# Light work beside the first experts in rounds without second experts, second DRAM tables for group 1, first scores in the attention

## The edit

m0 of the groups 0, 1 and 2 now takes the light work of its round beside it. During m0 of group 0 run: q of group 1, the routing of group 1, e and the opening of q of group 2. During m0 of group 1: the combination of group 0, e and the opening of q of group 3, and the attention front of group 0. During m0 of group 2: the attention tail of group 0 and the front of group 1. What is left of q (three parts of four) opens the next round. Group 1 of the first experts uses the tables XE[1] and YE[1], so its scatter need not wait for the loads of group 0. The first scores of the attention of groups 0 and 1 stand at slot 0 of their attention, no longer beside m0. The routing r1 of group 0 moves from beside m0 to beside the attention of round 2. GpSimd and the queue engine follow in order. The rounds from 3 on keep their order. The ScalarE part is like that of VectorE and is left out below, as are new functions that only number the layer norms and updates in the new order. The first piece of the diff is of the tables and of VectorE:

```diff
 
+        def rows_of(p, g):
+
+            return XE[1] if isinstance(g, int) and (p, g) == (0, 1) else XE[p]
+
+        def results_of(p, g):
+
...
                     pace(q)
                     pool.indirect_dma_start(
-                        XE[p], bass.IndirectOffsetOnAxis(ap=sidx[tab][:, k, t:t + 1], axis=0), rows[:, t, :], None,
...
+        FILL = (-1, 0, 1)
...
-                return "m0" if R.r is not None or R.i < NG else "attention" if R.i == NG else "round before"
+                return ("attention" if R.r is None and R.i in (2, NG) else
+                        "m0" if R.r is not None or R.i < NG else "round before")
...
+        def opening(R):
+
+            return R.r is None and R.i in (1, 2)
+
+        def both(R):
+
+            return R.r is None and R.i == 2
...
+                if R.has(-1) and not opening(R):
+                    b.put(*zip(FIRST_SCORES, first(R)))
...
+            left = []
...
+            def fill(R, ch):
...
+                if R.i == -1:
+                    b.put((0, lambda: dve.wait_ge(S["a_ones"], ONES)),
+                          (0, lambda: hold(dve, S["x_done"], NG + R.update("e", 2) + 1)))
...
+                    b.put(*zip((0, 0, 0), lq_), *zip((0, 2, 3, 4), qq))
...
+                    b.put((5, lambda: hold(dve, S["x_done"], NG + R.update("q", 2) + 1)),
+                          *zip((5, 5, 6), lr), *zip((11, 13, 14, 15, 17, 17, 18, 18), rt))
+                    le, ee, lq2, qq2 = gates(2, 3, R)
+                    b.put(*zip((8, 8, 9), le), *zip((15, 16, 18, 19), ee),
+                          (19, lambda: hold(dve, S["x_done"], NG + R.update("e", 3) + 1)),
+                          *zip((19, 19, 20), lq2), (22, qq2[0]))
+                    left[:] = qq2[1:]
+                if R.i == 0:
+                    cc = combine_dve(dve, 0, 0, R.run(SUMS, "c0"))
...
+                    b.put(*zip((3, 3, 4), le), *zip((8, 8, 9, 9), cc),
+                          (10, lambda: hold(dve, S["x_done"], NG + R.update("c0", 0) + 1)),
+                          *zip((10, 10, 11), la), *zip((13, 14, 16, 17), ee),
+                          (18, lambda: afront_dve(dve, 0, Chain(dve, S["a_ch"], 0))),
+                          (18, lambda: hold(dve, S["x_done"], NG + R.update("e", 3) + 1)),
+                          *zip((18, 18, 19), lq3), (21, qq3[0]))
+                    left[:] = qq3[1:]
+                if R.i == 1:
+                    ta = atail_dve(dve, 0, 0, ch)
+                    la = ln_dve(dve, L_MAIN + R.norm("a", 0), 1)
+                    b.put((2, ta[6]), *zip((4, 4, 5, 5, 7, 9), ta),
+                          (3, lambda: hold(dve, S["x_done"], NG + R.update("c0", 0) + 1)), *zip((3, 4, 6), la),
+                          (15, lambda: afront_dve(dve, 1, Chain(dve, S["a_ch"], A_CH))))
...
+                b = Beside()
+                if R.i in (0, 1):
+                    b.put(*((0, part) for part in left))
+                if opening(R):
+                    b.put(*((0, part) for part in first(R)))
+                if R.i != 0:
+                    lights(R, b)
+                if R.has(0) and R.i != 0:
...
+
+                if R.i in FILL:
+                    if R.i == -1:
+                        parts = ln_dve(dve, L_MAIN + R.norm("e", 2), 1) + tuple(e_dve(dve, 1, 1))
+                        for part in parts:
+                            part()
+                    experts_dve(dve, R.after().heavy("m0", 0), fill(R, ch))
+                    return
```

TensorE:

```diff
                 n = R.g(-1) if R.has(-1) else None
-                b = lights(R) if R.i != 0 else Beside()
+                b = Beside()
+                if R.i in (0, 1):
+                    b.put(*((0, part) for part in left))
+                if opening(R):
+                    b.put((0, lambda: pe.wait_ge(S["x_done"], NG + UPDATE_ORDER.index(("q", 3)) + 1)),
+                          *((0, part) for part in attend_pe(pe, n, None)))
+                if R.i != 0:
...
+
+                if n is not None:
+                    pe.wait_ge(S["a_osb"], 4 * NC * (n + 1))
+                if R.i in FILL:
+                    if R.i == -1:
+                        for part in list(e_turn_pe(pe, L_MAIN + R.norm("e", 2), 1)) + list(e_pe(pe, 1)):
+                            part()
+                    experts_pe(pe, [(0, R.after().heavy("m0", 0), fill(R))], R.g(1))
+                    return
```

GpSimd and the queue engine:

```diff
+                if R.i == 0:
+                    e_pool(pool, 2)
                 if R.has(1):
-                    s0 = scatter_pool(pool, 0, R.g(1), R.run(EXPERTS, "m0") if R.has(0) else None, paces["s0"])
+                    s0 = scatter_pool(pool, 0, R.g(1), R.run(EXPERTS, "m0") if R.has(0) and R.i != 0 else None,
+                                      paces["s0"])
                     s0[0]()
                     if n1 is None:
...
-                if R.has(2):
+                    e_pool(pool, 3)
+                if R.has(2) and R.i not in (0, 1):
...
+                N = R.after()
+                n0 = N.heavy("m0", 0)
+                if R.i == 1:
+                    b.put((NC - 1, lambda: experts_open_sp(sp, 0, 2, n0, 0, w)))
                 attend_sp(sp, R.g(-1) if R.has(-1) else None, b)
+                if R.i in FILL:
+                    b = Beside()
+                    if R.i == 1:
+                        b.put((3, lambda: atail_sp(sp, 0)))
+                    else:
+                        experts_open_sp(sp, 0, N.g(0), n0, 0, w)
+                    experts_sp(sp, 0, n0, b, 0, w)
+                    if R.i == 0:
+                        sp.wait_ge(S["a_ones"], ONES)
+                    if R.has(0):
+                        for part in afront_parts(sp, R.g(0)):
+                            part()
+                    return
```

More of the change, by code:

```diff
@@ L693, in free @@
             pass
+        def rows_of(p, g):
+            return XE[1] if isinstance(g, int) and (p, g) == (0, 1) else XE[p]
+        def results_of(p, g):
+            return YE[1] if isinstance(g, int) and (p, g) == (0, 1) else YE[p]
         def scatter_pool(pool, p, g, before, pace=free):
@@ L709, in some @@
                     pool.indirect_dma_start(
-                        XE[p], bass.IndirectOffsetOnAxis(ap=sidx[tab][:, k, t:t + 1], axis=0), rows[:, t, :], None,
+                        rows_of(p, g), bass.IndirectOffsetOnAxis(ap=sidx[tab][:, k, t:t + 1], axis=0), rows[:, t, :], None,
                         bounds_check=E * CAP - 1, oob_is_err=False).then_inc(S["m_scatter%d" % p], 16)
@@ L1743, in build, with order @@
         FIRST, LOOP, LAST = -2, 3, NG + 2
+        def order(head, seq):
+            out = list(head)
+            for j in range(2, LAST + 1):
+                out += [(name, j + d) for name, d in seq if 0 <= j + d < NG]
+            return out
+        NORM_ORDER = order((("e", 0), ("q", 0), ("r0", 0), ("e", 1), ("q", 1), ("r0", 1), ("e", 2), ("q", 2),
+                            ("e", 3), ("a", 0), ("q", 3), ("r0", 2), ("a", 1)), NORMS)
+        UPDATE_ORDER = order((("e", 0), ("q", 0), ("e", 1), ("q", 1), ("e", 2), ("q", 2), ("c0", 0), ("e", 3),
+                              ("q", 3), ("c0", 1), ("a", 0)), UPDATES)
         class Round:
@@ L1762, in run, with norm, update @@
                         n += 0 <= j + d < NG
+            def norm(self, name, d):
+                n = NORM_ORDER.index((name, self.i + d))
+                return n if self.r is None else self.r * len(NORMS) + n
+            def update(self, name, d):
+                n = UPDATE_ORDER.index((name, self.i + d))
+                return n if self.r is None else self.r * len(UPDATES) + n
             def heavy(self, kind, d):
@@ L1844, in heavy, with first @@
                     b.put(*r1(R))
[L1845 to L1849, removed]
+                if R.has(-1) and not opening(R):
+                    b.put(*zip(FIRST_SCORES, first(R)))
+                return b
+            def first(R):
+                n = R.g(-1)
+                return attend_dve(dve, n, Chain(dve, S["a_ch"], n * A_CH + 2), None)
@@ L1868, in one @@
                     ge = R.g(2)
-                    le = ln_dve(dve, L_MAIN + R.run(NORMS, "e"), ge)
-                    lq_ = ln_dve(dve, L_MAIN + R.run(NORMS, "q"), ge)
+                    le = ln_dve(dve, L_MAIN + R.norm("e", 2), ge)
+                    lq_ = ln_dve(dve, L_MAIN + R.norm("q", 2), ge)
                     ee = e_dve(dve, ge, ge)
-                    qq = q_dve(dve, NG + ge, ge, L_MAIN + R.run(NORMS, "q"), xn2, ROUND_Q)
+                    qq = q_dve(dve, NG + ge, ge, L_MAIN + R.norm("q", 2), xn2, ROUND_Q)
                     b.put((0, le[0]), (1, le[1]), (2, le[2]), (9, ee[0]), (10, ee[1]), (12, ee[2]), (13, ee[3]),
-                          (13, lambda: hold(dve, S["x_done"], NG + R.run(UPDATES, "e") + 1)),
+                          (13, lambda: hold(dve, S["x_done"], NG + R.update("e", 2) + 1)),
```

(87 more changed lines are left out.)

91 lines of the change are left out of this document (52 added, 39 removed).

## What the kernel has to compute

```python
x = x + 0.5 * ffn0(layernorm(x))          # q: int8-quantised rows @ 128x128, scales put back
x = x + nystrom_gate(layernorm(x))        # e: value = x @ wv; enc = x + xg[0]; sigmoid mix of alpha*value and enc
x = x + 0.5 * ffn0(layernorm(x))          # q again
x = x + 0.5 * moe(layernorm(x))           # first experts ("m0")
x = x + attention(layernorm(x))           # a: 16 heads of 8, keys = queries = values = x @ wq.T + bq
x = x + 0.5 * moe(layernorm(x))           # second experts ("m1")

def moe(x):                               # 8 groups of 1024 tokens
    raw = softmax(x @ router_w)           # 8 experts, top 2, at most 256 rows of a group each
    h = gelu(xe @ w0) * (xe @ w1)         # xe: the rows of a group dispatched to an expert, 128 -> 688
    return combine(h @ wo, gates)         # 688 -> 128, weighted rows put back
```

## Baseline

| what | value |
|---|---|
| median of 3 runs | 2824.11 us (2821.44 to 2825.17) |
| the profiled execution's own time | 2814.89 us |
| span of the profiled execution | 2813.2 us |
| TensorE busy | 2112.6 us, 75% |
| VectorE busy | 1525.6 us, 54% |
| ScalarE busy | 1237.1 us, 44% |
| GpSimd busy | 642.4 us, 23% |
| mean granted TensorE clock | 0.864 |

### One profiled run, no edit

One profiled execution on the slowest core, in us unless ns is written; L12 is line 12 of the kernel. 1 busy time (PEld: TensorE's weight loads), 2 busy tenths in 40 slices (PEclk: granted clock), 3 DMA queues, 4 the chain that ended last, 5 costly groups with the idle time before them and its releaser, 6 DMA issues.

```text
span 2813.2 us, 42977 instructions
## 1 busy us (share of the span) xinstructions
PE 2112.6 (75%) x13556; PEld 1588.2 (56%) x13556; DVE 1525.6 (54%) x4338; ACT 1237.1 (44%) x2620; POOL 642.4 (23%) x654
## 2 busy tenths in 40 slices
PE   2666663392785598898799889888998998858845
PEld 1544352271663475786577567656865876636634
DVE  4887494434265456656655755566566365355311
ACT  3766202343254345545553555446454445424411
POOL 2111002323022013223322331232233223122032
PEclk9777755595897699999999899999999999969967
DMA  8000000011211212132121223121322312212011
GB/s 235 1 0 0 1 0 0 22 35 32 53 50 38 57 33 51 49 85 62 51 74 52 52 57 79 48 51 51 85 60 58 84 54 66 56 45 58 27 46 38
DMA packets 228511, 140.39 MB, mean 50 GB/s; under 512 B 117073, under 2 KB 206284, under 8 KB 228306
## 3 DMA queue, kind: packets, MB, share of 16 engines
q1 hardware_dynamic: 173264, 84.55, 12.1%
q0 software_dynamic: 16928, 34.72, 4.3%
q10 hardware_dynamic: 38114, 18.53, 2.2%
HBM read 81.50 MB, written 57.15 MB: 49 GB/s over the span
## 4 chain that ended last, share of the span: by engine, by line
PE 55%; DVE 19%; issue 9%; ACT 9%; POOL 2%; DMA 2%; SPq 2%; ACTq 1%; DVEq 1%; POOLq 0%
PE PS L890 17%; PE PS L858 10%; PE PS L1183 4%; PE PS L1146 3%; PE PS L1169 3%; PE PS L1164 3%; PE PS L1337 2%; DVE small L327 2%; DVE AR L1068 2%; PE PS L893 2%; ACT AR L357 1%; DVE xnT L1245 1%; ACT AR L1119 1%; PE PS L849 1%; POOL AR L726 1%
## 5 line engine op out<-in xcount | busy, mean ns | idle before, releaser
L890 PE MATMUL PS<-AR,W 128*128 128x256 f32 x2560 | 640.0, 397 | 26.6 <-DVE AR L777 18.5
L777 DVE TENSOR_TENSOR AR<-AR,PS 128x512 f32<-128x512 f32 (+1 forms) x384 | 228.7, 597 | 637.3 <-ACT AR L819 513.1
L890 PEld LDWEIGHTS PS<-AR,W 128*128 128x128 f32 x2560 | 488.8, 200 | 98.9 <-DVE AR L777 17.3
L1068 DVE TENSOR_REDUCE AR<-PS 128x2 f32<-128x512 f32 x512 | 340.1, 688 | 220.5 <-PE PS L1169 122.9
L1119 ACT ACTIVATE AR<-PS 128x512 f32<-128x512 f32 x512 | 304.9, 600 | 347.6 <-PE PS L1169 337.9
L819 ACT ACTIVATE AR<-PS 128x512 f32<-128x512 f32 (+1 forms) x384 | 201.1, 525 | 580.9 <-PE PS L890 476.7
L858 PE MATMUL PS<-AR,WO 128*128 128x256 f32 (+1 forms) x1536 | 378.2, 388 | 0.0
L858 PEld LDWEIGHTS PS<-AR,WO 128*128 128x128 f32 (+1 forms) x1536 | 280.9, 190 | 77.0 <-issue 42.5
L1146 PE MATMUL PS<-AR 128*128 128x256 bf16 x1024 | 211.1, 295 | 57.4 <-DVE AR L1068 45.1
L1169 PE MATMUL PS<-AR,pick 96*128 96x256 bf16 x1024 | 207.8, 285 | 44.6 <-DVE AR L1081 42.2
L726 POOL DMA_INDIRECT AR<-YE,gidx x128 | 127.9, 999 | 456.3 <-ACT AR L1119 432.7
(11 more groups left out here) (348 smaller groups left out, 2933.3 us busy)
## 6 DMA issues: line engine op xcount, KB each, us to landing
AR<-XE SPq DMA_DIRECT2D x128, 128.0 KB
YE<-AR ACTq DMA_DIRECT2D x128, 128.0 KB
AR<-QD SPq DMA_DIRECT2D x384, 32.0 KB
QD<-AR SPq DMA_DIRECT2D x8, 768.0 KB, 5.1
AR<-KD SPq DMA_DIRECT2D x64, 96.0 KB
W<-in_L_ffn_w_kernel_dram SPq DMA_DIRECT2D x2, 2560.0 KB, 13.9
OD<-AR SPq DMA_DIRECT2D x128, 36.0 KB
X<-in_L_attn_dense_dram SPq DMA_DIRECT2D x8, 512.0 KB, 4.1
```

The costliest lines, as they stand in the source:

```text
L777: ins = dve.tensor_tensor(hf[:, cols], gl[i % 2][:, cols], H[:, 2 * (i % 2) + 1, cols], ALU.mult)
L890: mm = pe.matmul(H[:, b0, b * CAP:(b + 1) * CAP], w0[:, e, hb * P:(hb + 1) * P], xeT[e % 2], start=True, stop=True)
L1068: dve.tensor_reduce(mx[c % 2][:, :, b], score_bank(c, b).rearrange("p (h q) -> p h q", h=2), AX.X, ALU.max).then_inc(S["a_mx"], 1)
```

## Forecast, written ahead of the run

TensorE sets the pace in steady rounds, left alone; rounds -1 to 1 hold 192 us of light-work gaps. Less 5, 10, 22, 20, 15 and 20 us, 100 us are gained: 2724 us, range 2695 to 2762.

## On the chip

Faster: a run takes 2.4% less time than it did.

The changed kernel takes 2756.13 us (median of 8 runs, 2748.05 to 2760.15) against 2823.61 us for the kernel before on the same chip (8 runs). The ratio is 0.9762, with a 95% interval from 0.9743 to 0.9782: some 67 us less. The profiled execution took 2746.85 us for a span of 2745.1 us, against 2813.2 us. From here on kernels are compared by their ratio to the kernel before that ran beside them, since that one itself had medians of 2823.6, 2818.6 and 2821.8 us in three sessions.

A forecast was written before the change was run, and what follows sets the result against it.

The forecast's parts named there:

- the sum: Rounds -1 to 1: 192 - 5 - 10 - 22 - 20 - 15 - 20 = 100 us gained.
- The gaps: Rounds -1 to 1: three stretches with only light work, 27, 90 and 75 us, 192 in all, run beside experts instead.
- about 5 us at the first: Before the first experts of group 0: loads and start still follow the scatter, so about 5 us come back.
- the 10 us: After group 0's experts: group 1's scatter waits for routing at slot 18 of 24 and ends later, leaving about 10 us open.
- The light matmuls: Light work moved beside experts: 45 us of TensorE at half clock, costing some 22 us at full clock.
- The stalls: Inside the first experts: light chains stall engines that issue in order, costing about 20 us.
- The first scores: Start of two attentions: uncovered scores cost 15 us each, 30 in all, against 10 beside the experts: 20 us net.
- The remaining q and the keys: After the expert passes: remaining q of groups 2 and 3 and attention keys through DRAM after slot 18 add 15 us.

## Afterwards

### Why the prediction was right on the whole, and where it was wrong

The forecast was 2724 us, faster, within 2695 to 2762; measured were 2756, near the slow end of the range. The direction and its reason held. The gain, 67 us instead of 100, was two thirds of the sum, and the forecast would have been further off if some of its terms had not been too high.

**The main cause.** The three rounds without second experts had 27, 90 and 75 us in which almost only chains of light work, and the transfers between them, ran. The change runs these chains under the first experts. With everything else of the change left in, but the light work put in front of the three passes again, the kernel took 2839 us, slower than the one before beside it (2819 us), and each pass took 66 to 68 us. The overlap is the whole gain, about 85 us, and all else together, the uncovered first scores above all, costs about 18.

**The gaps.** The forecast let all three vanish but for about 5 us at the first and 10 us at the second. The second, between the first experts of groups 0 and 1, shrank from 68.4 to 5.4 us, and the third, ahead of the experts of group 2, from 56.2 to 6.8, where the forecast left nothing. The reason given for the 10 us was a scatter of group 1 that ends after the experts of group 0. It ended at 638.4 us, 3 us ahead of them, partly because that pass had become so long; what fills the 5.4 us is the end of q of group 2. The first gap was wrong: 18.7 us were left of 26.2. The forecast took the start of the first pass to be set by the scatter and the load. The rows were there, and TensorE had transposed them at 533.4 us, but ScalarE had e of group 1 and the norm of q of group 1 ahead of the copy that the first expert needs. With q one slot later the pass started 7.9 us after the scatter, and took 10.8 us longer. The light work stood where it had been: the scatter of group 1 followed 87.3 us after that of group 0, against 87.6. This points to the light chain, which begins only with the end of e of group 1, as what sets the end of that pass; no run took that chain alone away.

**The light matmuls.** The forecast put 22 us of TensorE on them at full clock. They are 8.6, 7.5 and 5.5 us in the three passes, 21.6 in all, summed from the trace.

**The stalls: the mis-sized term.** The forecast had "in-order stalls of the light chains inside the experts: about 20". The passes became 66.3 us longer than passes alone; without the 21.6 us of light matmuls that leaves 44.7 for waits and for a clock that fell from 0.97 and 0.96 to 0.92 and 0.90 in the first two. Of these 44.7 us, 37 are idle time of TensorE and 7 longer matmuls. That is 25 us over the term (21 if one starts, as the forecast did, from the passes of before without their waits for rows). The engines in the way were not full: ScalarE and VectorE were at most 54% busy. A pass needs a step of ScalarE and one of VectorE every 2.8 us; a norm's eight statistics, its root between two table loads, and eight row passes are 1.6, 2.9 and 3.2 us at a stretch. With the roots left out of the norms (14 table loads of 1.28 us, 18 us of ScalarE, nothing of TensorE or VectorE) the kernel took 2739 us, a ratio of 0.971 against 0.976. The three passes were 10.8 us shorter and all the stages 13.9. It is shown that ScalarE's table loads cost time there although the engine was half idle, some 11 of their 18 us in the passes. Whether by standing in front of the experts' steps or by making the light chain longer is not shown, nor how the rest of the 45 us divides between ScalarE's row passes, VectorE's norms and the exchange between them.

**Moving a single wait.** That removing one visible wait returns its length was a wrong expectation of the experiments, not of the forecast. Of the wait of 14.3 us at the start of the first pass 10.7 were taken away by the later q, and the time did not change (ratio 0.9775 against 0.9762). A wait of 8.7 us in the second pass went with a later norm of q of group 3, and the pass became about 2 us shorter.

**The first scores.** Forecast 15 us for each uncovered opening, measured 14.5 and 14.1: right. What they had cost beside the experts, put at 10 us, was not measured. The remaining q and the keys were put at 15 us. From the last expert matmuls of group 1 to the first scores it was 6.7 us, behind group 2 it was 0.7: 8 us too much.

**What the forecast left out.** The routing of group 0 for the second experts now stands beside the attention of group 1, which grew from 89.1 to 101.0 us. The sum had no term for it. The growth does not come from the overlap, as the same attention took 102.7 us with the light work in front of the passes. The routing's share of it was not isolated.

**The other DRAM table.** The forecast did not price it. With the first XE table for group 1 too the time was 2756 us, ratio 0.979 against 0.976 with intervals that overlap: a few us at most. The traces give no reason for even these: the indices come 21 us after the last of the loads that the table frees the scatter from.

Together, counted from the forecast's own passes: 14 us at the first start, 21 in the passes, 7 at the third gap and 13 in the two attentions were missing; 5 at the second gap, 8 at q and the keys and 1 at the first scores were over. That is 41 us net, against the 36 by which the forecast of 100 exceeds the 64 that the stages gained; the last 5 lie in small gaps and in where the forecast cut its stretches.

### What to carry to other kernels

A gap filled with serial chains from elsewhere returns the gap, less what the host stage is stretched by, and the stretch is not the added busy time: measure the host stage alone (67 us here) and count every lump of light work longer than the host's own step on the engines that the host needs. When waits move as parts are moved, do not chase single waits; shorten the light chain itself (here by its table switches) and see whether the stage shortens. And price what the freed work is moved to, not only what it is moved from.

### What the runs showed of the hardware

At one place of the trace small VectorE operations took six times as long while GpSimd copied. The timeline after, VectorE and GpSimd at 719 us:

```profile
719.29 4.00 POOL L1040 COPY tmp<-AR 128x512 bf16<-128x512 bf16 x4 [37.74 <-DVE AR L973]
720.70 0.65 DVE L332 TENSOR_TENSOR small<-small 128x8 f32<-128x8 f32 x1
721.28 1.06 DVE L333 TENSOR_TENSOR small<-small 128x8 f32<-128x8 f32 x1
722.26 1.06 DVE L334 TENSOR_TENSOR small<-small 128x8 f32<-128x8 f32 x1
```

The same 128x8 operation at L333 took 0.165 us in the median of 57. A GpSimd copy takes 1.05 us there, and each of the five small steps of this norm ended within 0.03 us of the end of a copy, so each waited for one copy. The Trainium skill, page "SBUF — State Buffer", section "Who interferes with whom", says that a VectorE instruction with two SBUF inputs contends with a GpSimd instruction that reads SBUF, and calls the shared ports an exclusive lock; for VectorE's 2-port modes it adds that the one that comes second fully blocks while the other's instruction runs. The trace agrees with such a block for these operations with two inputs too, 1.06 against 0.165 us.

A switch of ScalarE's tables can cost its load and no more. After the root at 565.88 the load starts at 566.20 and the next activation at 567.50, in the timeline of ScalarE:

```profile
565.88 0.30 ACT L351 ACTIVATE small<-small,epsc 128x8 f32<-128x8 f32 x1 [2.09 <-DVE small L337]
566.20 1.28 ACT L827 ACT_TABLE_LOAD   x1
567.50 0.38 ACT L827 ACTIVATE AR<-PS 128x256 f32<-128x256 f32 x1
```

The Trainium skill, page "ScalarE: Activation LUTs", section "What ACT_TABLE_LOAD costs", gives about 2.66 us for a switch, of which 1.38 are a drain. The trace has the load of 1.28 but not the drain: 1.32 us lie between the end of the root and the start of the next activation. The measurement decides here. At 45 of the trace's 111 table loads the load starts within 0.05 us of the end of the instruction ahead and the next activation within 0.05 us of the end of the load; at the others ScalarE stood idle before or behind the load, and the trace does not say whether a drain is in that time.
